# Edge scores of a graph attention layer: half of the heads' sums moved to TensorE, table loads and staging reordered

**Profiler page.** How to read it: one execution, slowest core, us unless ns; L and a number is a source line. 1 busy time by engine, 2 the same in 40 slices (tenths; PEclk the granted TensorE clock), 3 DMA queues, 4 the chain that set the end, 5 groups by cost and what they waited for, 6 DMA issues and landing times.

```text
span 908.7 us, 9535 instructions
## 1 busy us (share of the span) xinstructions
PE 653.1 (72%) x2813; PEld 312.7 (34%) x2837; DVE 546.2 (60%) x1503; ACT 268.7 (30%) x1097; POOL 229.5 (25%) x234
## 2 busy tenths in 40 slices
PE   4952436423238519963879989349999999999997
PEld 2420112111127514431455544223344334344342
DVE  3457998989879994458363242645458744444433
ACT  1104766556542313331131010202222222222222
POOL 5144677777735310000000000011011111111100
PEclk9985556755557859986969999759999999999999
DMA  8598488887748078012000001647999999999920
GB/s 336 195 381 314 139 261 265 258 262 253 245 174 317 1 256 367 1 42 97 1 0 1 0 1 69 256 152 284 404 410 417 409 403 403 417 418 413 415 93 36
DMA packets 46742, 208.28 MB, mean 229 GB/s; under 512 B 8144, under 2 KB 12752, under 8 KB 37088
## 3 DMA queue, kind: packets, MB, share of 16 engines
q1 hardware_dynamic: 27152, 145.70, 40.2%
q0 software_dynamic: 19536, 61.95, 20.3%
HBM read 200.45 MB, written 10.31 MB: 232 GB/s over the span
## 4 chain that ended last, share of the span: by engine, by line
PE 48%; DVE 9%; DMA 3%; issue 1%; ACT 1%; DVEq 0%; POOLq 0%
PE bank L789 12%; PE bank L817 6%; PE bank L809 6%; PE bank L701 4%; PE bank L716 3%; DMA R<-tok_tab,slot_tok 3%; PE bank L522 2%; PE bank L623 2%; PE bank L629 2%; PE bank L517 2%; PE bank L778 2%; PE bank L734 1%; PE bank L731 1%; DVE sm L1082 1%; PE bank L725 1%
## 5 line engine op out<-in xcount | busy, mean ns | idle before, releaser
L900 ACT ACTIVATE R<-R 128x128 f32<-128x128 f32 x384 | 113.0, 295 | 108.4 <-DVE R L1203 108.4
L566 PE MATMUL bank<-R 128*128 128x384 bf16 x144 | 50.1, 482 | 125.9 <-DVE R L1164 125.9
L789 PE MATMUL bank<-R 128*64 128x512 f32 x432 | 111.9, 610 | 0.0
L475 POOL DMA_INDIRECT R<-tok_tab,slot_tok x36 | 36.1, 1002 | 294.7 <-DVE slot_f L1560 286.6
L522 PE MATMUL bank<-R,late 128*128 128x512 f32 x168 | 81.3, 645 | 2.3 <-DMA R<-L_Ww 2.3
L1572 DVE TENSOR_TENSOR R<-R,bank 128x256 f32<-128x256 f32 x36 | 15.1, 419 | 102.1 <-ACT R L980 102.1
L817 PE MATMUL bank<-R 128*128 128x512 bf16 x301 | 72.7, 380 | 3.6 <-issue 2.1
L1199 DVE TENSOR_TENSOR R<-R 128x1032 f32<-128x1032 f32 x48 | 59.0, 1228 | 25.1 <-DMA R<-tab_dst,e_i 12.4
L900 ACT ACTIVATION_READ_ACCUMULATOR R<-R 128x1 f32 x384 | 71.6, 187 | 0.0
L566 PEld LDWEIGHTS bank<-R 128*128 128x128 bf16 x144 | 13.3, 119 | 158.0 <-DVE R L1164 148.9
L435 POOL DMA_INDIRECT score<-late,e_i x48 | 56.3, 1172 | 31.4 <-DVE late L1158 15.8
(11 more groups left out here) (343 smaller groups left out, 1161.6 us busy)
## 6 DMA issues: line engine op xcount, KB each, us to landing
R<-L_w SPq DMA_DIRECT2D x54, 1536.0 KB, 10.6
late<-L_w SPq DMA_DIRECT2D x18, 1536.0 KB, 9.8
R<-L_w SPq DMA_DIRECT2D x2, 3072.0 KB, 15.2
score<-R POOLq DMA_DIRECT2D x9, 512.0 KB, 12.9
R<-score SPq DMA_DIRECT2D x3, 1536.0 KB, 10.2
R<-L_Ww SPq DMA_DIRECT2D x2, 2048.0 KB, 14.2
R<-L_W SPq DMA_DIRECT2D x4, 1024.0 KB, 8.8
tab_src<-R SPq DMA_DIRECT2D x3, 516.0 KB, 2.7
```

Of the source, the lines that this page charges most:

```text
L566: last = pe.matmul(pb[s][:, 0:N], oh[:, e % 2, 0, P * s:P * s + P], oh[:, e % 2, 1, :], start=(e == 0), stop=(e == ET - 1))
L789: last = pe.matmul(pb[4 + i % 2][halves[h], :], xeT[i % 2][:, k, halves[h]], w13[(2 * i + h) % NWB][:, k, :], start=(k == 0), stop=(k == K ...
L900: act_.activation(own, own, ACT.Copy, accum_out=w_e3[:, t, h:h + 1]).then_inc(S("heads_summed"), 1)
```

**Timings so far.**

| what | before |
|---|---|
| median of 3 runs (lowest to highest) | 909.15 us (907.5 to 909.95) |
| the profiled execution, its own time and its span | 910.56 us, 908.7 us |
| busy: TensorE, VectorE, ScalarE, GpSimd | 72%, 60%, 30%, 25% |
| tables to DRAM, loop over edge tiles, what follows | up to 67 us, 74 to 264 us, to 908.7 us |
| 160 to 200 us: VectorE, GpSimd, TensorE busy; clock; DMA share | 36.2, 31.2, 14.5 of 40 us; 0.64; 0.81 |
| 200 to 240 us: the same | 36.2, 31.5, 13.1 of 40 us; 0.50; 0.78 |
| 280 to 320 us: TensorE busy; clock | 27.9 of 40 us; 0.84 |
| first source gather; first target gather; first addition | 42.25; 66.96; 74.2 us |
| what the DMA engines moved, 47 to 80 us | about 410 GB/s |
| addition of the gathered rows (L1199), VectorE | 48 of 1228 ns |
| a 128x512 float32 operation of VectorE (L1224) | 685 ns |
| one-hot product 128x384 (L566), TensorE | 144 of 482 ns |

**Reference program.**

```python
x1, x2 = x[edges[0]], x[edges[1]]
e = jnp.concatenate([x1, x2], axis=1) @ Ww + bw      # 6144 x 1024
e = e.reshape(-1, 8, 128).transpose(1, 0, 2)         # 8 heads of 128
e = leaky_relu(e, 0.01)
w = (e @ Wa + ba)[..., 0]                            # one score per edge and head
mat = full((8, n, n), -inf).at[:, edges[0], edges[1]].set(w)
mat = nan_to_num(softmax(mat, axis=-1))
y = mat @ (x @ Wv + bv)                              # per head
```

**Modification.**

- Heads 0 to 3: TensorE transposes the added rows of a tile (four 128x128 float32 transposes into a PSUM bank), ScalarE applies Relu with the scale 0.99 from that bank, and four products with one column, Wa, give the four sums in the bank's first columns. Heads 4 to 7 keep the product on VectorE, now 512 wide, and the sums on ScalarE. The linear share is added in two parts and one tile later, and so is the scatter issued.
- The search for repeated edges goes by groups of three tiles in one bank, with each group's keys led by those of the tile before it; the three projections of V go to one bank, at tiles 20, 24 and 28.
- The first part of Ww is loaded right behind x, and the fill of the score table waits for it. The target table is built in buffers of its own, so it waits for no store of the source table. Wv and the loads behind it wait until six tiles have their scores.
- Nine source gathers are issued ahead of the loop instead of thirteen, the other four in its first tiles; there are five target buffers instead of six.
- Two semaphores of a much later stage are merged with others.

```diff
-NGF = 13
-NGD = 6
-V_FROM = 4
+NGS = 13
+NGA = 9
+NGD = 5
+KEYS = 3
+V_AT = (20, 24, 28)
+Z_BANK = (4, 5, 7)
...
-        dup_s = R2[:, 1024:1536].bitcast(bf16)
-        prod = [R2[:, 1536:2560], r1(ROW * NGD, 1024)]
-        lsc = prod[0]
-        ab = [R2[:, 2560 + ROW * j:2560 + ROW * j + ROW] for j in range(NT)]
+        dup_s = R2[:, 1024:1408].bitcast(bf16)
+        reluT = [R2[:, 1536:2048], R2[:, 2048:2560]]
+        prod = [r1(ROW * NGD, 512), r1(ROW * NGD + 512, 512)]
+        lsc = R2[:, 1536:2560]
         ga = [r1(10240 + ROW * j, ROW) for j in range(7)] + [R2[:, 12288 + ROW * j:12288 + ROW * j + ROW] for j in range(6)]
         gd = [r1(ROW * j, ROW) for j in range(NGD)]
+        ab = [R2[:, 2560 + ROW * j:2560 + ROW * j + ROW] for j in range(NT)]
+        ab_dst = ga[NGA:NGA + NT]
+        fill_s = ga[NGS - 1]
...
+            ww = a["L0_Ww"].rearrange("(c p) n -> p c n", p=P)
+            sp.dma_start(Ww[:, 0:4, :], ww[:, 0:4, :]).then_inc(S("Ww_loaded_src"), 16)
             sp.dma_start(src_i, srcd.rearrange("(p t) -> p t", p=P)).then_inc(S("edges_loaded"), 16)
             sp.dma_start(dst_i, dstd.rearrange("(p t) -> p t", p=P)).then_inc(S("edges_loaded"), 16)
-            ww = a["L0_Ww"].rearrange("(c p) n -> p c n", p=P)
+            sp.dma_start(wa, a["L0_Wa"].rearrange("(p o) -> p o", o=1)).then_inc(S("rows0_loaded"), 16)
             for row, name in ((war, "L0_Wa"), (bar, "L0_ba")):
                 sp.dma_start(row, a[name].partition_broadcast(P)).then_inc(S("rows0_loaded"), 16)
-            sp.dma_start(Ww[:, 0:4, :], ww[:, 0:4, :]).then_inc(S("Ww_loaded_src"), 16)
             sp.dma_start(Ww[:, 4:8, :], ww[:, 4:8, :]).then_inc(S("Ww_loaded_dst"), 16)
...
-                sp.dma_start(tab_dst[P * t:P * t + P, :], ab[t]).then_inc(S("dst_rows_stored"), 16)
+                sp.dma_start(tab_dst[P * t:P * t + P, :], ab_dst[t]).then_inc(S("dst_rows_stored"), 16)
+            sp.wait_ge(S("w_ready"), 6)
             sp.dma_start(Wv, a["L0_Wv"].rearrange(chunks, p=P)).then_inc(S("Wv_loaded"), 16)
...
-            pool.memset(ga[NGF - 1], NEG).then_inc(S("no_token_ready"), 1)
+            pool.memset(fill_s, NEG).then_inc(S("no_token_ready"), 1)
             pool.wait_ge(S("no_token_ready"), 5)
+            pool.wait_ge(S("Ww_loaded_src"), 16)
             fill = score.rearrange("n h -> (n h)").rearrange("(q p c) -> q p c", p=P, c=1024)
             for q in range(9):
-                pool.dma_start(fill[q], ga[NGF - 1][:, 0:1024]).then_inc(S("score_filled"), 16)
+                pool.dma_start(fill[q], fill_s[:, 0:1024]).then_inc(S("score_filled"), 16)
...
             def gather_src(t):
-                j = t % NGF
-                if t == NGF - 1:
+                j = t % NGS
+                if t == NGS - 1:
                     pool.wait_ge(S("score_filled"), 16 * 9)
-                if t >= NGF:
-                    pool.wait_ge(S("rows_added"), t - NGD + 1)
+                if t >= NGS:
+                    pool.wait_ge(S("w_ready"), t - NGS + 1)
+                landed = "first_src_rows" if t < NGA else "next_src_rows" if t < NGS else f"edge_rows{t % NGD}"
                 pool.indirect_dma_start(out=ga[j], out_offset=None, in_=tab_src[:, :],
-                                        in_offset=bass.IndirectOffsetOnAxis(ap=src_i[:, t:t + 1], axis=0)).then_inc(S("first_src_rows") if t < NGF else S(f"edge_rows{t % NGD}"), 16)
+                                        in_offset=bass.IndirectOffsetOnAxis(ap=src_i[:, t:t + 1], axis=0)).then_inc(S(landed), 16)
...
-            for t in range(NGF):
+            for t in range(NGA):
                 gather_src(t)
             pool.wait_ge(S("dst_rows_stored"), 16 * NT)
             for t in range(4):
                 gather_dst(t)
             for t in range(ET):
-                if t >= 1:
-                    scatter_score(t - 1)
+                if t >= 2:
+                    scatter_score(t - 2)
                 if t + 4 < ET:
                     gather_dst(t + 4)
-                if NGF <= t + 4 < ET:
+                if t < NGS - NGA:
+                    gather_src(t + NGA)
+                if NGS <= t + 4 < ET:
                     gather_src(t + 4)
+            scatter_score(ET - 2)
             scatter_score(ET - 1)
...
+            def edge_keys(g):
+
+                if g:
+                    pe.wait_ge(S("dup_used"), g)
+                for j in range(KEYS + 1):
+                    e = KEYS * g + j - 1
+                    if e < 0:
+                        continue
+                    o = pb[6][:, P * j:P * j + P]
+                    pe.matmul(o, src_h[:, e:e + 1].to_broadcast([P, P]), ident16[:, 0:P], start=True, stop=False)
+                    last = pe.matmul(o, dst_h[:, e:e + 1].to_broadcast([P, P]), ident16[:, P:2 * P], start=False, stop=True)
+                last.then_inc(S("key_psum"), 1)
+
+            def transpose_rows(t):
+
+                pe.wait_ge(S("rows_added"), t + 1)
+                if t >= 3:
+                    pe.wait_ge(S("w_ready"), t - 2)
+                for h in range(H // 2):
+                    last = pe.transpose(pb[Z_BANK[t % 3]][:, P * h:P * h + P], ga[t % NGS][:, P * h:P * h + P], ident[:, :])
+                last.then_inc(S("zT_psum"), 1)
+
+            def sum_heads(t):
+
+                pe.wait_ge(S("edge_relu_ready"), t + 1)
+                for h in range(H // 2):
+                    last = pe.matmul(pb[Z_BANK[t % 3]][:, h:h + 1], reluT[t % 2][:, P * h:P * h + P], wa, start=True, stop=True)
+                last.then_inc(S("sums_psum"), 1)
+
+            edge_keys(0)
+            pe.wait_ge(S("rows0_loaded"), 48)
             for e in range(ET):
-                if e % 4 == 0:
-
-                    g = e // 4
-                    if g >= 2:
-                        pe.wait_ge(S("dup_used"), g)
-                    for j in range(4):
-                        o = pb[6 + g % 2][:, P * j:P * j + P]
-                        pe.matmul(o, src_h[:, e + j:e + j + 1].to_broadcast([P, P]), ident16[:, 0:P], start=True, stop=False)
-                        last = pe.matmul(o, dst_h[:, e + j:e + j + 1].to_broadcast([P, P]), ident16[:, P:2 * P], start=False, stop=True)
-                    last.then_inc(S("key_psum"), 1)
-                if e % 4 == 2 and V_FROM <= e // 4 < V_FROM + NT:
-                    v = e // 4 - V_FROM
-                    if v == 0:
-                        pe.wait_ge(S("Wv_loaded"), 64)
-                    project(v, 3 + v, xT, Wv).then_inc(S("V_psum"), 1)
-
+                transpose_rows(e)
                 pe.wait_ge(S("onehot_ready"), e + 1)
                 for s in range(NT):
                     last = pe.matmul(pb[s][:, 0:N], oh[:, e % 2, 0, P * s:P * s + P], oh[:, e % 2, 1, :],
                                      start=(e == 0), stop=(e == ET - 1))
                 last.then_inc(S("onehot_used"), 1)
+                if e % KEYS == 1 and e // KEYS + 1 < ET // KEYS:
+                    edge_keys(e // KEYS + 1)
+                if e:
+                    sum_heads(e - 1)
+                if e in V_AT:
+                    v = V_AT.index(e)
+                    if v == 0:
+                        pe.wait_ge(S("Wv_loaded"), 64)
+                    else:
+                        pe.wait_ge(S("V_ready"), v)
+                    project(v, 3, xT, Wv).then_inc(S("V_psum"), 1)
+            sum_heads(ET - 1)
 
             pe.wait_ge(S("cnt_ready"), 1)
-            pe.wait_ge(S("dup_used"), 12)
+            pe.wait_ge(S("dup_used"), ET // KEYS)
+            pe.wait_ge(S("w_ready"), ET)
...
+                act_.wait_ge(S("zT_psum"), t + 1)
+                if t >= 2:
+                    act_.wait_ge(S("sums_psum"), t - 1)
+                act_.activation(reluT[t % 2], pb[Z_BANK[t % 3]][:, :], ACT.Relu, scale=1.0 - SLOPE).then_inc(S("edge_relu_ready"), 1)
                 act_.wait_ge(S("prod_ready"), t + 1)
-                for h in range(H):
+                for h in range(H // 2):
                     own = prod[t % 2][:, P * h:P * h + P]
-                    act_.activation(own, own, ACT.Copy, accum_out=w_e3[:, t, h:h + 1]).then_inc(S("heads_summed"), 1)
+                    act_.activation(own, own, ACT.Copy, accum_out=w_e3[:, t, H // 2 + h:H // 2 + h + 1]).then_inc(S("heads_summed"), 1)
...
-                dve.wait_ge(S("src_rows_stored"), 16 * NT)
                 dve.wait_ge(S("Ww_loaded_dst"), 32)
                 for half in range(2):
                     dve.wait_ge(S("dst_rows_psum"), 2 * t + half + 1)
-                    tt(ab[t][:, D * half:D * half + D], pb[(5, 0)[half]][:, :], bwr[:, D * half:D * half + D], ALU.add).then_inc(S("dst_half_ready"), 1)
+                    tt(ab_dst[t][:, D * half:D * half + D], pb[(5, 0)[half]][:, :], bwr[:, D * half:D * half + D], ALU.add).then_inc(S("dst_half_ready"), 1)
                     dve.wait_ge(S("dst_half_ready"), 2 * t + half + 1)
-                    linear_part(ab[t], half, S("dst_rows_ready"), bar)
```

(101 more changed lines are left out.)

**Outcome.** The edit cost 0.77% of the run time.

| | before | changed |
|---|---|---|
| median, on the chip of the first comparison | 909.15 us (905.83 to 912.24, 11 runs) | 915.65 us (910.94 to 923.61, 11 runs) |
| ratio, changed to before | | 1.0077, 95% interval 1.0047 to 1.0106 |
| the profiled execution, its own time and its span | 910.56 us, 908.7 us | 922.83 us, 921.1 us |
| first addition of gathered rows; scores read back | 74.2; 266.3 us | 64.7; 274.3 us |
| TensorE busy and its clock, 66 to 266 us | 73.1 of 200 us, 0.55 | 178.3 of 200 us, 0.59 |

The executions of one kernel spread over 6 to 13 us, and the profiled one of the changed kernel was 7 us above its median; a second profiled execution, at 914.4 us of span, has the read back at 269.9 us. So 4 to 8 us are lost by the read back, although the loop begins 9.5 us earlier.

What follows compares the result with a forecast made beforehand. GpSimd was taken to bind the steady loop; its end at 40 + 198 + 7 + 6 = 251 us instead of 264, with nothing changed behind it, brings about 12 us to the end: 897 us, range 886 to 911.

Steps and rivals of the forecast that it cites:

- The forecast of the loop's end: Edge-tile loop: GpSimd ends at about 40 + 198 + 7 + 6 = 251 us instead of 264.
- the first gather: Start of GpSimd's queue: it comes some 2 us earlier than 42.3 us, entered as about 40 us.
- 198 us of issues: GpSimd in the loop: two gathers and one scatter a tile, 4.1 us a tile over 48 tiles.
- the target table: GpSimd's wait for the target table: 7 us in the sum, against 8.1 us before.
- small waits: GpSimd's remaining short waits in the loop, put at 6 us in the sum.
- the raised clock: TensorE in the loop: the extra work was expected to lift its clock from half, as at 280 to 320 us (0.84).
- The rival: Loop: TensorE needs about 4.4 us or more a tile at half clock, VectorE's one-hots wait, about 920 us; slower 0.13.
- The start: Table stage: first addition at about 64 us instead of 74, first gather some 2 us earlier; about 12 us reach the end.
- VectorE's shorter row: VectorE in the loop: product row 1.23 to about 0.69 us, some 0.25 us a tile less, buying little by itself.
- Behind the loop: After the edge-tile loop: nothing changes, so about 12 us gained reach the end.

**Why the prediction was wrong.**

**The main cause.** The kernel became slower, 915.65 us against 909.15, because four heads' transposes and one-column products nearly filled TensorE at its half clock: 178 of the 200 us from 66 to 266 us busy at a mean clock of 0.59, where the kernel before had 73 us at 0.55. VectorE then stood 43.6 us for TensorE's results, against 1.6 us before, and GpSimd's scatters waited 25.2 us for VectorE's finished scores. Without these transposes, products and the Relu between them the kernel took 901.3 us (0.9911 of before, 0.9881 to 0.9942) instead of 915.65. Two parts of it were shown, each by one edit: the half clock (products of 64 equal columns raised the clock from 0.59 to 0.82 in the loop and gave 909.41 us, 0.999 of before) and the place where VectorE waits for the projections of V (taken one tile later: its wait fell from 21.7 to 6.0 us and the time to 911.72 us, 0.9994). Both together gave 906.6 us, 0.9957 of before (0.992 to 0.9995). The changed kernel measured again beside that last one took 915.6 us, 1.0066.

```profile
L598 PE MATMUL bank<-R 128*128 128x65 f32 x120 | 14.0, 273 | 0.0
```

With products of 64 columns in the loop the busy time fell, from 178 to 143 us, and the clock rose to 0.82. The Trainium skill, "TensorE: Matmul & The Clock Gate", Part 1: The HAM clock gate, has the throttled state as the default and activity as what releases it. The trace shows both states in one loop (four transposes took 1.09 us as a rule and 0.66 us behind a projection of V), but in this case a higher busy share in the profile did not go with a higher clock.

**What that did to the sum.** The forecast of the loop's end was 40 us for the first gather, 198 us of issues, 7 us for the target table and 6 us of small waits. In the profiled execution the first three were 39.5, about 195 and 9.9 us; the small waits were 28.2 us, of which 25.2 us are the scatters' waits for scores. TensorE's work stood in that sum at nothing, on the strength of the raised clock, and it came back as this term.

**The rival was named, and priced too dear.** The strongest way to a slower end was given rightly: half clock, TensorE over a tile's time, 920 us, with a chance of 0.13. It measured 915.65. Its 4.4 us a tile counted a weight load of 0.33 us for each of four transposes and four products, 2.6 us, and so 1.8 us for the rest. To the start of what follows, the transposes took 0.90 us and the products 1.57 us, though each product is two loads and two matmuls, since these overlap; that is 2.5 us. The one-hot products (0.96 us) and the keys (0.94 us in every third tile) were the term that was too large, 1.3 us a tile instead of 1.8. A mean tile at half clock was 3.74 us, below GpSimd's 4.1 us, so the mean alone does not explain a loss. The way was another too: VectorE did not wait with its one-hots, as the rival had it, but 21.9 us for the sums of a tile and 21.7 us for the three projections of V. Those are 15.7 us more in the same queue, and while VectorE stands for one it has not handed over the next rows, so TensorE is idle for 2.09 us behind it. The prediction did not name the projections at all.

**The start came out as forecast, but not its worth.** First addition at 64.7 us (forecast 64), first gather at 39.5 us (forecast 40), wait for the target table 9.9 us (forecast 7). With the new staging, gather order and groups of three but all heads on VectorE and ScalarE as before, the kernel took 910.55 us, 1.0022 of before (0.9994 to 1.005): ten microseconds earlier at the start were worth nothing measurable. Part of it is seen in that trace: source gathers put off from before the loop into it add 4 issues, 5 us, to a queue that is full there; the issues themselves took 3.34 us a tile instead of 3.22, which is 6 us over 48 tiles; and VectorE waited 7.1 us for V instead of 1.6. Whether these are the reason, and why the issues are longer, was not tested.

**VectorE's shorter row was worth more than said.** The product took 693 ns instead of 1229, as forecast, and the prediction gave it little by itself since GpSimd binds. Between the kernel with the staging alone (910.55 us) and the one with VectorE's product halved and no heads on TensorE (901.3 us) lie 9 us. ScalarE's sums were halved too, but VectorE had waited only 2.4 us for ScalarE. The likely reading, not tested by itself, is that VectorE and GpSimd share the bound of that loop: each waits for the other in turn, and relieving one shortens the sum. With TensorE out of the way, the forecast 897 us would have been 4 us too low, not 19, but that nearness is luck: the start, which was to give the 12 us, gave nothing measurable, and the row, which was to give little, gave 9.

**Behind the loop.** The prediction took it that nothing changes there. From the read back to the end the spans have 642.4 us before, 640.8 us with the staging alone and 641.8 us without TensorE's heads. The five executions with the heads on TensorE (the changed kernel twice, V later, wide products, both) have 644.3 to 646.8 us. So some 2 to 4 us of the loss lie behind the loop in every trace that was taken; what causes them stays open.

**What to carry to other kernels.**

Work moved to an engine that looks idle has to be priced at the clock which that stretch really grants it, and summed over the whole loop with everything else in the engine's queue, rare items included; here VectorE stood as long for three projections (21.7 us) as for the sums of all tiles (21.9 us). Before counting on a raised clock, look for a stretch of the same kind of instruction, not for one with the same busy share. In a loop of three engines in a ring, take a rare result one turn later than its maker issues it, after the next turn's input has been handed over. Gathers that fit ahead of the loop may be better left there when the issuing queue is full inside; here that is argued from the 4 issues added, not tested.

**What the runs showed of the hardware that was not expected.**

- TensorE at 24.7 of 25 us busy stayed at half clock (0.50) with float32 transposes, bf16 one-hot products and float32 products of one column; in the second execution it was 22.95 of 25 us at 0.57. The same stream with the last ones 64 columns wide ran at 0.96 in the same 25 us, and at 0.82 over 66 to 266 us.
- Widening a product from 1 to 64 columns cost next to nothing at the same clock: four products (eight instructions) took 0.95 us one column wide and 1.00 us 64 wide at full clock, 1.71 and 1.81 us at half clock. The first row is of the changed kernel's second execution, the second of the kernel with wide products, where the clock was low:

```profile
142.16 0.95 PE L587 MATMUL bank<-R 128*128 128x1 f32 x8
```

```profile
141.97 1.81 PE L587 MATMUL bank<-R 128*128 128x64 f32 x8
```
